# Router matmul with its weights stationary in four column groups; final normalisation by four blocks at a time

## The edit

The router's weights are loaded into a tile padded with zeros to 32 columns and become the stationary side: k-tile k goes to column group k of the array (32 output partitions), and 512 tokens of x1T move. That gives 16 matmuls into the four down_ps banks ahead of the first gate. ScalarE and VectorE copy two banks each to SBUF; 16 matmuls with a constant 0/1 matrix (join, 9 columns) then add the four groups and bring tokens to partitions, between the first gate and the first up. The softmax and top 2 on VectorE come earlier, the counting product goes from step 3 to 2, the indexing one from 7 to 6. At the end, statistics and rstd have a place for each of the 16 blocks, so no block waits for an older one's normalisation. The statistics start at step 39 instead of 37 and come four blocks a step, GpSimd takes the power for four blocks at once, behind the adds of the third quarter (fourth quarter for blocks 8 to 11), and VectorE normalises the first twelve blocks; the last four are treated as before.

```diff
-CONST_COLS = C_STEP + TILES
+C_JOIN = C_STEP + TILES
+CONST_COLS = C_JOIN + NR
...
+    tables[:, C_JOIN:C_JOIN + NR] = lane[:, None] % (P // KT) == np.arange(NR)[None, :]
...
-    PREFIX_AT, INDEX_AT, FIRST_TILE_AT, STATS_AT = 3, 7, 9, 37
...
-        r_raw = sb("r_raw", [P, KT, NR])
+        r_wide = sb("r_wide", [P, KT, P // KT])
...
-        bn6, mv, rstd = sb("bn6_y", [P, 2, 6]), sb("mv_y", [P, 2, 2]), sb("rstd_y", [P, 2, 3])
-        half = sb("half_y", [P, 1])
+        bn6, mv, rstd = sb("bn6_y", [P, NB, 6]), sb("mv_y", [P, NB, 2]), sb("rstd_y", [P, NB, 3])
+        half = sb("half_y", [P, BT])
...
+        join = tables[:, C_JOIN:C_JOIN + NR]
+
+        logit_parts = e_raw[:, 0:S]
...
             def load_y(tt):
                 view = x1T[:, :, tt * TN:(tt + 1) * TN]
                 sp.wait_ge(x_lo_made, KT * (tt + 1))
-                sp.wait_ge(logit_mm, 1)
+                sp.wait_ge(part_mm, NT)
                 sp.dma_start(view, x1_dram[tt * TN:(tt + 1) * TN, :].rearrange("(b p) n -> p b n", p=P)).then_inc(y_loaded[tt], 16)
...
             def store_out(b):
-                sp.wait_ge(y_normed, b + 1)
+                if b < NB - BT:
+                    sp.wait_ge(y_normed, b + 1)
+                else:
+                    sp.wait_ge(last_normed, b - (NB - BT) + 1)
                 sp.dma_start(out[b * P:(b + 1) * P, :], y_block(b)).then_inc(stored, 16)
...
             experts = {}
-            sp.dma_start(r_raw[:, :, :], W_router_gate.rearrange("(k p) n -> p k n", p=P)).then_inc(router_loaded, 16)
+            sp.wait_ge(r_cleared, 1)
+            sp.dma_start(r_wide[:, :, 0:NR], W_router_gate.rearrange("(k p) n -> p k n", p=P)).then_inc(router_loaded, 16)
+            sp.dma_start(tables[:, :], ident_in).then_inc(tables_loaded, 16)
             load_raw(1)
             load_wd(0)
             load_wd(1)
             load_raw(2)
-            sp.dma_start(tables[:, :], ident_in).then_inc(tables_loaded, 16)
-            sp.dma_start(index8[:, :], index_in).then_inc(tables_loaded, 16)
+            sp.dma_start(index8[:, :], index_in).then_inc(index_loaded, 16)
...
-                if stage == "gate" and n > STATS_AT + 1:
-                    for b in range(2 * (n - STATS_AT - 2), 2 * (n - STATS_AT - 1)):
+                if stage == "down" and STATS_AT + 2 <= n:
+                    for b in range(BT * (n - STATS_AT - 2), BT * (n - STATS_AT - 1)):
                         store_out(b)
-            for b in range(2 * (NU - STATS_AT - 2), NB):
+            for b in range(BT * (NU - STATS_AT - 2), NB):
                 store_out(b)
             sp.wait_ge(stored, 16 * NB)
...
         @block.gpsimd
         def _(pool):
+            pool.memset(r_wide[:, :, :], 0.0).then_inc(r_cleared, 1)
             pool.memset(half[:, :], -0.5).then_inc(pool_ready, 1)
...
                         pool.indirect_dma_start(y_block(b), None, slots_dram, bass.IndirectOffsetOnAxis(ap=slot_i[:, at:at + 1], axis=0),
                                                 compute_op=ALU.add).then_inc(added[b % 4], 16)
 
-            def rstd_of(b):
-
-                pool.wait_ge(y_mv, b + 1)
-                nc.gpsimd.tensor_scalar(rstd[:, b % 2, 1:2], mv[:, b % 2, 1:2], 1.0, LN_EPS, ALU.mult, ALU.add).then_inc(y_var, 1)
-                pool.wait_ge(y_var, b + 1)
-                nc.gpsimd.tensor_tensor(rstd[:, b % 2, 0:1], rstd[:, b % 2, 1:2], half[:, :], ALU.pow).then_inc(y_rstd, 1)
+            def rstd_of(blocks):
+
+                n, done = len(blocks), len(blocks) + blocks[0]
+                part = slice(blocks[0], done)
+                pool.wait_ge(y_mv, done)
+                nc.gpsimd.tensor_scalar(rstd[:, part, 1], mv[:, part, 1], 1.0, LN_EPS, ALU.mult, ALU.add).then_inc(y_var, n)
+                pool.wait_ge(y_var, done)
+                nc.gpsimd.tensor_tensor(rstd[:, part, 0], rstd[:, part, 1], half[:, 0:n], ALU.pow).then_inc(y_rstd, n)
+
+            def shift_of(b):
+
                 pool.wait_ge(y_rstd, b + 1)
-                nc.gpsimd.tensor_scalar(rstd[:, b % 2, 2:3], mv[:, b % 2, 0:1], rstd[:, b % 2, 0:1], -1.0, ALU.mult, ALU.mult).then_inc(y_shift, 1)
-
-            add_rows(range(0, 4))
-            add_rows(range(4, 8))
-            for b in range(2):
-                rstd_of(b)
-            add_rows(range(8, 12))
-            for b in range(2, 6):
-                rstd_of(b)
-            add_rows(range(12, 16))
-            for b in range(6, NB):
-                rstd_of(b)
+                nc.gpsimd.tensor_scalar(rstd[:, b, 2:3], mv[:, b, 0:1], rstd[:, b, 0:1], -1.0, ALU.mult, ALU.mult).then_inc(y_shift, 1)
+
+            def quarter(tt):
+                return range(BT * tt, BT * (tt + 1))
+
+            add_rows(quarter(0))
+            add_rows(quarter(1))
+            add_rows(quarter(2))
+            rstd_of(quarter(0))
+            rstd_of(quarter(1))
+            add_rows(quarter(3))
+            rstd_of(quarter(2))
+            for b in quarter(3):
+                rstd_of([b])
+                shift_of(b)
 
         @block.scalar
         def _(act):
...
 
             def normalise(b):
-                act.wait_ge(y_shift, b + 1)
-                nc.scalar.activation(y_block(b), y_block(b), ACT.Identity, bias=rstd[:, b % 2, 2:3], scale=rstd[:, b % 2, 0:1]).then_inc(y_normed, 1)
+                act.wait_ge(y_shift, b - (NB - BT) + 1)
+                nc.scalar.activation(y_block(b), y_block(b), ACT.Identity, bias=rstd[:, b, 2:3], scale=rstd[:, b, 0:1]).then_inc(last_normed, 1)
+
+            def take_parts(tt):
+                act.wait_ge(part_mm, tt + 1)
+                nc.scalar.copy(logit_parts[:, tt * TN:(tt + 1) * TN], down_ps[tt][:, :]).then_inc(part_taken, 1)
 
             for k in range(KT):
                 split_x(0, k)
             split_gu(0)
+            for tt in (1, 3):
+                take_parts(tt)
             split_gu(1)
             split_wd(0)
             split_wd(1)
...
                     if n:
                         act.wait_ge(h_made, n)
                     nc.scalar.activation(silu[:, :], gate_ps[:, :], ACT.Silu).then_inc(silu_made, 1)
+                    if n == 0:
+                        act.wait_ge(route, 4)
+                        nc.scalar.activation(logits[:, :, :], logits[:, :, :], ACT.Exp).then_inc(exp_made, 1)
                 if stage == "up":
                     if n + 2 < NU:
                         split_gu(n + 2)
                     split_hidden(n)
-                    if n == 0:
-                        act.wait_ge(route, 4)
-                        nc.scalar.activation(logits[:, :, :], logits[:, :, :], ACT.Exp).then_inc(exp_made, 1)
                 if stage == "down":
                     if n + 2 < NU:
                         split_wd(n + 2)
                     if 4 <= n % UN < 4 + KT and n // UN + 1 < NT:
                         split_x(n // UN + 1, n % UN - 4)
-                    for b in range(2 * (n - STATS_AT), 2 * (n - STATS_AT + 1)):
-                        if 0 <= b < NB - BT:
...
+            def take_parts(tt):
+                dve.wait_ge(part_mm, tt + 1)
+                nc.vector.tensor_copy(logit_parts[:, tt * TN:(tt + 1) * TN], down_ps[tt][:, :]).then_inc(part_taken, 1)
+
...
             def router_hits():
-                dve.wait_ge(tables_loaded, 32)
+                dve.wait_ge(tables_loaded, 16)
+                dve.wait_ge(index_loaded, 16)
...
             def statistics(b):
                 dve.wait_ge(evacuated, b + 1)
                 dve.wait_ge(row1_added[b % 4], 16 * (b // 4 + 1))
-                nc.vector.bn_stats(bn6[:, b % 2, :], y_block(b)).then_inc(y_bn, 1)
+                nc.vector.bn_stats(bn6[:, b, :], y_block(b)).then_inc(y_bn, 1)
                 dve.wait_ge(y_bn, b + 1)
-                if b >= 2:
-                    dve.wait_ge(y_normed, b - 1)
-                nc.vector.bn_aggr(mv[:, b % 2, :], bn6[:, b % 2, :]).then_inc(y_mv, 1)
+                nc.vector.bn_aggr(mv[:, b, :], bn6[:, b, :]).then_inc(y_mv, 1)
+
+            def normalise(b):
+                dve.wait_ge(y_rstd, BT * (b // BT + 1))
+                nc.vector.tensor_scalar(y_block(b), y_block(b), mv[:, b, 0:1], rstd[:, b, 0:1], ALU.subtract, ALU.mult).then_inc(y_normed, 1)
 
             def lower_expert(i, half):
                 dve.wait_ge(e_hi_made, 2 * i + half + 1)
...
             for k in range(KT):
                 split_x(0, k)
             split_gu(0)
+            for tt in (0, 2):
+                take_parts(tt)
             split_gu(1)
             split_wd(0)
             split_wd(1)
 
             for stage, n in ORDER:
                 if stage == "gate":
+                    if n == 0:
+                        router_logits()
+                        router_probs()
+                    if n == 1:
+                        router_hits()
                     if n == PREFIX_AT:
                         take_before()
                         place_experts()
...
                         split_gu(n + 2)
```

(49 more changed lines are left out.)

## The program it belongs to

```python
# x: (1, 2048, 512), 16 heads of 32, window 256; E = 8 experts, top 2, I_MOE = 352, I_SH = 1408
x = layernorm(x + attention(x))          # sliding-window causal attention, RMS norm of q and k, rope
logits = x @ W_router.T                  # (2048, 8)
rw, sel = top_k(softmax(logits), 2)
combine = scatter of rw at sel           # (2048, 8)
sh = (silu(x @ Ws_gate) * (x @ Ws_up)) @ Ws_down          # shared expert
shared_out = sh * sigmoid(x @ W_sgate.T)                  # one more router column
eo = (silu(x @ We_gate[e]) * (x @ We_up[e])) @ We_down[e] # for each expert e
x = layernorm(x + shared_out + sum_e eo * combine[e])
```

## Where the time went without the edit

| what | value |
|---|---|
| measured, median of 3 runs | 1134.67 us (1134.11 to 1134.91) |
| the profiled execution: time | 1130.08 us |
| its span | 1128.2 us |
| PE busy | 1054.4 us (93%) |
| DVE, ACT, POOL busy | 767.7, 632.9, 412.1 us |
| mean granted TensorE clock | 0.965 |
| granted clock, 1082 to 1087 us, and TensorE busy there | 0.58, 4.99 us |
| granted clock, 1104 to 1114 us | 0.87 |
| indirect add of 128 rows (POOL, line 904) | 32 times, 1639 ns mean |

### Its profile

One profiled execution on the slowest core, in us unless ns is written; L12 is line 12 of the kernel. 1 busy time (PEld: TensorE's weight loads), 2 busy tenths in 40 slices (PEclk: granted clock), 3 DMA queues, 4 the chain that ended last, 5 costly groups with the idle time before them and its releaser, 6 DMA issues.

```text
span 1128.2 us, 19960 instructions
## 1 busy us (share of the span) xinstructions
PE 1054.4 (93%) x7180; PEld 874.4 (78%) x7180; DVE 767.7 (68%) x1173; ACT 632.9 (56%) x1287; POOL 412.1 (37%) x546
## 2 busy tenths in 40 slices
PE   4899999999999859998999999999999999999964
PEld 3677777777777648887888888888888888888853
DVE  4888787787777742593767676776867677773434
ACT  4566666666666633233565666666666666653333
POOL 4577887787777620001000010010001001004783
PEclk8899999999999996899899999999999999999988
DMA  5111111111111014135777898887888888856993
GB/s 198 42 39 31 31 31 37 53 31 31 31 31 49 20 30 139 38 122 186 225 255 241 258 280 291 256 266 260 261 263 262 289 270 260 266 170 162 234 185 110
DMA packets 125760, 175.80 MB, mean 156 GB/s; under 512 B 10624, under 2 KB 64256, under 8 KB 125664
## 3 DMA queue, kind: packets, MB, share of 16 engines
q1 hardware_dynamic: 117936, 155.92, 44.2%
q0 software_dynamic: 7728, 18.62, 7.0%
HBM read 155.90 MB, written 18.61 MB: 155 GB/s over the span
## 4 chain that ended last, share of the span: by engine, by line
PE 57%; DVE 2%; issue 1%; DMA 1%; ACT 0%; SPq 0%; POOL 0%; POOLq 0%; DVEq 0%; ACTq 0%
PE gate_ps L1299 4%; PE gate_ps L1300 3%; PE gate_ps L1301 3%; PE up_ps L1300 3%; PE up_ps L1301 3%; PE up_ps L1299 3%; PE down_ps L1326 3%; PE down_ps L1325 3%; PE down_ps L1324 3%; PE e_up_ps L1350 3%; PE e_up_ps L1351 2%; PE e_up_ps L1352 2%; PE e_gate_ps L1359 2%; PE e_up_ps L1359 2%; PE e_up_ps L1361 2%; PE e_gate_ps L1361 2%
## 5 line engine op out<-in xcount | busy, mean ns | idle before, releaser
L886 POOL DMA_INDIRECT rows<-x_dram,token_i x39 | 40.4, 1036 | 519.8 <-PE e_gate_ps L1341 424.0
L1182 DVE TENSOR_TENSOR e_lo<-e_raw,e_hi 128x1408 fp32r<-128x1408 f32 x78 | 126.5, 1623 | 45.8 <-ACT e_hi L955 45.8
L955 ACT CAST e_hi<-e_raw 128x1408 fp32r<-128x1408 f32 x78 | 107.5, 1379 | 55.8 <-PE e_up_ps L1361 55.8
L316 ACT ACTIVATE prob<-score_ps,nbias 128x256 f32<-128x256 f32 x256 | 119.8, 478 | 8.7 <-DVE nbias L412 8.6
L256 POOL TENSOR_TENSOR probT<-probT,masks 128x256 f32<-128x256 f32 x128 | 97.4, 782 | 67.1 <-DVE probT L433 67.0
L1187 DVE TENSOR_TENSOR ed_lo<-ed_raw,ed_hi 128x1024 fp32r<-128x1024 f32 x39 | 47.8, 1225 | 70.4 <-ACT ed_hi L963 70.4
L412 DVE TENSOR_REDUCE nbias<-score_ps 128x2 f32<-128x512 f32 x128 | 88.4, 691 | 4.4
L1299 PE MATMUL gate_ps<-x_hi,gu_lo 128*128 128x512 f32 x176 | 73.7, 419 | 18.0 <-issue 11.8
L324 ACT COPY probT<-probT_ps 128x512 f32<-128x512 f32 x64 | 37.6, 587 | 92.9 <-PE probT_ps L540 92.9
L506 PE MATMUL proj_ps<-wqkv_lo,xT_hi 128*128 128x512 f32 x180 | 79.4, 441 | 0.0
L904 POOL DMA_INDIRECT x1T<-expert_rows,slot_i x32 | 52.5, 1639 | 55.8 <-DMA expert_rows<-rows 45.2
(11 more groups left out here) (221 smaller groups left out, 2982.9 us busy)
## 6 DMA issues: line engine op xcount, KB each, us to landing
e_raw<-in_We_gu SPq DMA_DIRECT2D x78, 704.0 KB, 4.6
ed_raw<-in_We_down SPq DMA_DIRECT2D x39, 512.0 KB, 4.1
raw_ring<-in_Ws_gu SPq DMA_DIRECT2D x58, 256.0 KB, 5.5
wd_raw<-in_Ws_down SPq DMA_DIRECT2D x44, 256.0 KB, 5.0
expert_rows<-rows SPq DMA_DIRECT2D x39, 256.0 KB, 2.1
gu_raw<-in_Ws_gu SPq DMA_DIRECT2D x30, 256.0 KB, 5.0
ed_raw<-in_We_down SPq DMA_DIRECT2D x39, 192.0 KB, 4.7
xT_in<-in_xT SPq DMA_DIRECT2D x16, 256.0 KB, 2.8
```

Of the source, the lines that this page charges most:

```text
L316: nc.scalar.activation(prob[:, g % 2, h, :], score_ps[:, h, 0:2 * P], ACT.Exp, bias=nbias[:, s % 2, head:head + 1], scale=1.0, accum_out=r ...
L955: nc.scalar.copy(e_hi[:, half * HK:(half + 1) * HK, :], raw_half(i, half)).then_inc(e_hi_made, 1)
L1182: nc.vector.tensor_tensor(e_lo[:, part, :], raw_half(i, half), e_hi[:, part, :].bitcast(FP32), ALU.subtract).then_inc(e_lo_made, 1)
```

## Measured

New time over old: 0.9678, so faster.

The changed kernel takes 1097.6 us (1094.88 to 1098.53) against 1134.39 us: a ratio of 0.9678, 95% interval 0.9659 to 0.9696, so 36.8 us less by the medians. Executions of the kernel before spread from 1129.4 to 1135.6 us over all runs of this study, and the profiled one (1130.08 us, span 1128.2) is near the low end; the profiled one of after took 1098.48 us (span 1096.7). The two traces can thus account for 31.5 us. Of the 5 us between that and the medians, some 4 are that the profiled execution of before was a short one.

The account below looks back on a forecast made before the run. The prediction took TensorE (93% busy) to bound the kernel. Savings of 14 (front), 5 (middle) and 15 us (end) make 34 us, so 1134.7 - 34, about 1100 us, between 1091 and 1111.

Parts of the forecast that it names:

- three savings of 14, 5 and 15 us: Front (router), middle (before the first expert) and end (bn_aggr's wait for normalisation), summing to 34 us.
- A term at the front: Front: 3 us taken back because the counting product, one step earlier, will wait for VectorE's top 2.
- the cause named for the middle: Before the first expert: indexing one step earlier brings the weights earlier; 5 of 7 us expected back.
- the reason given for the end: End: with a place for every block, bn_aggr's wait for ScalarE's normalisation has no cause; 15 us saved.
- 5 us for the group matmuls: Ahead of gate 0: the 16 new matmuls cost about 5 us, 3.5 to 7 by the clock.
- gate 0 starting 3 us later: Front: group matmuls run partly inside TensorE's 6.2 us wait for gu_lo, so gate 0 starts some 3 us later.
- a join of 6 us: Front: the join, 32 records of the old router's kind, costs 6 us.
- Overlap of the groups: Router: matmuls on 32-column groups overlap, about 0.08 us each for 128 moving columns, four times that for 512.
- the front's 14 us: Router: about 15 us saved, perhaps 2 more of slow clock, 3 us taken back; net 14 us.
- The delay of 1 us: End: VectorE's added normalisations may delay the last evacuations by 1 us.

## Afterwards

### Why the prediction was right, and where it was not

The forecast was 1100 us (1091 to 1111) by three savings of 14, 5 and 15 us; the kernel takes 1097.6 us. The direction, the place of the two large savings and roughly their size held. A term at the front, the cause named for the middle and the reason given for the end did not. That the sum came so near is in part luck: by the traces the front saved 3.6 us more than forecast and the middle 3.1 us less.

**Main cause.** Two savings of nearly the same size, on different stretches (gate n below is the start of step n's gate matmuls on TensorE). With only the router's part of the change the kernel took 1113.25 us against 1133.64 (-20.4), with only the end's part 1114.88 us (-18.8). At the front 64 float32 matmuls with 9 moving columns, 23.8 us on TensorE, became 16 in four column groups (5.9 us) and 16 of joining (4.3 us). Of the 17.6 us that the stretches at the front give, some 7 are less work: at the full clock the old router would take about 14.3 us, the new one about 3.5 + 3.6. Some 2 are group matmuls that run while TensorE had to wait anyway (from the last projection to gate 0 pass 10.5 us before, and after 14.1, of which 5.9 are the group matmuls), and the other 8 or so are time at the lower clock, in which the old router spent most of its run. These three are estimates from the traces; the last section has the clock. At the end TensorE's waits of 8.8 and 3.1 us are gone, and some 4 us of slow clock behind them (TensorE needs 51.2 us from gate 40 to its last matmul before, 35.5 after).

**The router: held.** Predicted were 5 us for the group matmuls, gate 0 starting 3 us later, and a join of 6 us; the traces show 5.9, 3.5 and 4.3 us. Overlap of the groups was read from attention's 32-column matmuls, and it is what makes them cheap: with all four k-tiles in one group the same 16 matmuls took 15.9 us instead of 5.9, and the kernel 1107.34 us. Even so its stretch from attention's last projection to gate 7 took 93.2 us against 100.6 before, with no less work for TensorE at the full clock (14.0 us and the join against 14.3): turning the matmul round gains by less time at the lower clock and by running in part where TensorE waited anyway, and the groups bring the rest. The Trainium skill (TensorE: Matmul & The Clock Gate, Part 3) tells of matmuls running concurrently in the same array, with 2.38x for three column tiles of 512 columns; the traces agree that they run together, and this case gives 4.0x for four, once both stretches are put on the full clock.

**A term that was too high.** 3 us were taken back for a wait of the counting product on VectorE's top 2. It did not come: in the trace after, gate 1 to gate 2 takes 8.7 us with no gap, counting product included. So the front's 14 us were too few; the traces give 17.6 (19.2 + 1.9 - 3.5).

**The middle: the step that failed.** The wait before the first expert was put down to weights that arrive late, and 5 us were expected of asking for them one step earlier. It gave 1.9 us, and undoing that alone gave a kernel of 1099.46 us and a wait of 5.9 instead of 4.3 us. The transfer that does stand in TensorE's chain before is not one of the experts' weights: ScalarE waited 4.45 us for the shared expert's next gate and up weights, which landed 10.8 us after their issue, at 532.2 us, and in the kernel after, where it is out of the way, TensorE waits 4.3 instead of 5.6 us. The waits of the kernel before, 528 to 545 us:

```profile
PE e_gate_ps L1359 <- DVE e_lo L1182: 5.6, 1, 5.6
ACT gu_hi L936 <- DMA raw_ring<-in_Ws_gu: 4.5, 1, 4.5
```

Most of the wait is work. In the kernel after, behind the down stage of step 7, ScalarE splits wd, x, the expert's rows and its weights, VectorE follows, and TensorE's first expert matmul comes 4.8 us after that down stage has ended, with no transfer left to wait for:

```profile
516.58 0.62 ACT wd_hi L959
517.20 0.52 ACT x_hi L947
517.72 0.49 ACT xe_hi L986
518.21 1.27 ACT e_hi L972
...
519.50 1.64 DVE e_lo L1209
...
521.27 0.40 PE e_gate_ps L1404
```

This is the chain of waits of the kernel after (start, length, what). It holds no transfer, so no earlier load shortens it.

**The end: right in size, wrong in reason.** 15 us were forecast, because with a place for every block bn_aggr, VectorE's step that closes the statistics of a block, has nothing to wait for; the traces show 14.0 us (15.4 with only the end changed). But the places are not what saves them: given 16 places and nothing else, the kernel before took 1133.11 us, ratio 1.0, and the wait moved from VectorE's bn_aggr to ScalarE's normalisation (13.2 us), with TensorE still waiting 11.8 us. The cause is that an engine that works in order asked for rstd while GpSimd had eight indirect adds, one every 1.85 us, ahead of it. With the places and ScalarE's request merely moved later, TensorE had no wait left, and the kernel took 1125.78 us, held at its end by ten single rstds of 1.27 us. In the change, as its trace reads, it is the statistics from step 39 and the normalisation two steps behind them that keep the request late, and rstd for four blocks at once (1.05 us for the power of four, 0.55 for one) that keeps GpSimd's tail short. The places are, by the code, only what allows this; without them the rest was not run. The saving at the end thus came from parts of the change on which the forecast did not count, and that its size held is luck. The delay of 1 us that was allowed for VectorE's normalisations came as 1.7 us: TensorE gains 15.7 us behind gate 40 and the first evacuation 14.0, and 1.3 of the 1.7 are a wait for the rstd of blocks 8 to 11, which stands behind GpSimd's last add.

**The 5 us between traces and medians** are a matter of which executions were profiled: before, one 4.3 us below its median, and after, one 0.9 us above. Each half of the change shows such a surplus too (18.8 against 15.5 us, 20.4 against 14.9), all of them against the same short profiled execution of before, 1130.08 us where the median is 1133.7. A part of the spread lies in attention, which no run changed: its last projection comes at 415.3 us in that execution, and between 414.5 and 417.6 us in the other seven. The rest was not traced to a stretch.

### What to carry to other kernels

When a wait names a buffer, ask what its owner waits for in turn: taking the buffer's limit away hands the wait to the next engine in line, and only moving the request, or what stands ahead of it in the producer's queue, takes it away. A matmul with few output columns of weights and many tokens can gain by being turned round, so that the tokens move and the groups of 32 columns work side by side; here that, with the join, took 10.2 us instead of 23.8, and the granted clock of the stretch has to be counted in. A transfer that ends a wait in a stretch is not its cause until the work behind it is shorter than the stretch.

### What the hardware showed that was not expected

TensorE's clock fell while TensorE was busy without a gap. In the kernel before it rose to 1.00 in the first gate and up, and fell a few us into the router's 9-column matmuls, with no wait anywhere. Its stretches, with the busy time of TensorE first and the granted clock third from the end; the first two rows are the router ahead of the fall and behind it, the others lie within them:

```profile
433.75:437.60 3.85, 3.85 (x37) 3.85 (x35) 2.51 (x3) 2.85 (x3) 0.00 (x0) 1.00 0.18 58
437.60:457.36 19.76, 19.76 (x96) 19.76 (x95) 0.00 (x0) 0.00 (x0) 0.00 (x0) 0.50 0.09 25
...
436.00:437.00 1.00, 1.00 (x11) 1.00 (x11) 0.90 (x2) 0.86 (x1) 0.00 (x0) 1.00 0.00 0
437.00:438.00 1.00, 1.00 (x10) 1.00 (x9) 0.00 (x0) 0.00 (x0) 0.00 (x0) 0.82 0.25 75
438.00:439.00 1.00, 1.00 (x6) 1.00 (x6) 0.00 (x0) 0.00 (x0) 0.00 (x0) 0.50 1.10 327
...
442.00:457.30 15.30, 15.30 (x73) 15.30 (x74) 0.00 (x0) 0.00 (x0) 0.00 (x0) 0.50 0.00 0
```

A record is longer than the distance to the next, so each stretch also counts a few that began ahead of it. By their starts the records follow one another every 0.112 us at 1.00 and every 0.213 us at 0.50, so the 128 would have taken about 14.3 us at 2.4 GHz instead of 23.8 (an estimate): some 9.5 us of the old router's time were the lower clock, and a good part of what the change saves is that it is out of there sooner. The join of the kernel after, 4.15 us of 9-column matmuls, also ends at 0.50, and the 12 matmuls of the up stage behind it run at 0.43 us each instead of 0.23. The Trainium skill (TensorE: Matmul & The Clock Gate, Part 1) says that the clock follows how busy TensorE has been. By its records this stretch does not agree: TensorE shows no gap at either level. But the ends of matmul records are modelled, so a row of records without a gap does not show how much of the array works. That the 9-column matmuls are the reason is read from their coincidence in the traces of both kernels, where TensorE stood idle for 0.9 to 4 us shortly ahead of every other fall, and was not tried by itself.

The power of -1/2 on GpSimd costs 0.55 us for one column and 1.05 us for four, and took 2.26 us once, while VectorE worked beside it without a gap; this was not looked into.
